# A cross-network and tower kernel: squares split through PSUM, a reordered opening, another assignment of product kinds

## The edit

- The squares: ScalarE writes the full-precision square into a PSUM bank (`acc0`, or `h1` for block 0) and no longer into the SBUF tile `zsq`, which is gone; VectorE's split reads it there. ScalarE makes the squares at item 4 and the copy of x at item 6 (before: both at 7), and both use `acc0`, one after the other. VectorE splits the squares at item 6 and makes the shifted products at item 7 (before: both at 10). TensorE's layer 0 stands behind item 6 (before: 9). The end of layer 0 on ScalarE stands at item 10 (before: 11).
- The kinds of the items: F / D / P go from 28 / 29 / 71 to 26 / 32 / 70, at other places. The items that are anywhere D or P go from 15 to 13, so the split weights are smaller.
- VectorE writes a low part ahead of the product of the same position, not behind it; its ring has 2 tiles (before 1), the ring of GpSimd's has 3 (before 4).
- The opening: the load of the split weights has its own semaphore; their low part is made half by VectorE and half by GpSimd, in front of the gathers of block 2; x is split from `x4` in SBUF with no copy in PSUM; 12 warm-up matmuls of fp32r stand where 2 of float32 stood, behind the gathers of block 0; replicated tiles are made and taken in another order; the copies of the replicated x of block 1 go out ahead of the store of block 2.

```diff
--- before.py
+++ after.py
@@ -57,9 +57,9 @@
...
 PICKED = FIELDS + SHIFTED
-REP_BY = "ADDAAAAA"
+REP_BY = "ADAAAAAA"
 REP_BANK = (6, 4)
-REP_AFTER_TILE = {0: 1, 2: 2}
+REP_AFTER_TILE = {0: 1, 1: 2}
@@ -73,10 +73,10 @@
 LATE_STEPS = 3
-KIND_FIRST = "FFFDPDDPPDDDPDDP"
-KIND_MIDDLE = "FFPDPFPDPPPDFPPD"
-KIND_LATE = "PFPPFPPDPPDPFPPD"
-KIND_LAST = "FFPPFPDPPDDPFPPD"
+KIND_FIRST = "FFFFFDPPPFPPFPDD"
+KIND_MIDDLE = "FFPDPDPDPPDPFPDP"
+KIND_LATE = "FFPPPDPPPDPPFDPP"
+KIND_LAST = "DDPPFPDPFDFPFDPD"
@@ -95,29 +95,32 @@
...
 CUT = tuple(it for it in ALL if any(of_kind(b, it, "DP") for b in range(STEPS)))
+W_LO_DVE = len(CUT) // 2
...
 HIGH_RING = 4
-LOW_RING = {"D": 1, "P": 4}
+LOW_RING = {"D": 2, "P": 3}
...
 PE_LOW_AFTER = {"D": 1, "P": 2}
-ACT_LAYER2 = 4
-ACT_X4 = 7
-ACT_LAYER1 = 17
-ACT_LAYER0 = [12] + [11] * (STEPS - 1)
+ACT_LAYER2 = 5
+ACT_SQ = 4
+ACT_X4 = 6
+ACT_LAYER1 = 16
+ACT_LAYER0 = [12] + [10] * (STEPS - 1)
...
 DVE_SUM2 = 9
-DVE_Z0 = [8] + [10] * (STEPS - 1)
+DVE_SQ = 6
+DVE_Z0 = [8] + [7] * (STEPS - 1)
 SQ_AFTER = 2
-PE_LAYER0 = [8] + [9] * (STEPS - 1)
+PE_LAYER0 = [8] + [6] * (STEPS - 1)
...
 EMB_RING = 4
-GATHER_AT = (0, 0, 4, 6, 6, 8, 13, 13)
-WARM = 2
+GATHER_AT = (0, 2, 4, 5, 5, 8, 11, 15)
+WARM = 12
@@ -152,7 +155,6 @@
...
         z0 = sb("z0", [P, KT0 - 1, TOK])
-        zsq = sb("zsq", [P, TOK])
@@ -163,8 +165,8 @@
         x_cut = z_lo["D"][:, 0, 0, :]
-        pick_shifted = z_lo["P"][:, 1, 0, 0:SHIFTED]
-        pick_rep = z_lo["P"][:, 2:4, :, :].rearrange("p a b t -> p (a b t)")
+        pick_shifted = z_hi[:, 1, 0, 0:SHIFTED]
+        pick_rep = z_hi[:, 2:4, :, :].rearrange("p a b t -> p (a b t)")
@@ -199,8 +201,8 @@
...
         ids_loaded, index_ready = sem("ids_loaded"), sem("index_ready")
-        w0_loaded, bias_loaded, w_loaded, top_loaded = (sem("w0_loaded"), sem("bias_loaded"), sem("w_loaded"),
-                                                        sem("top_loaded"))
+        w0_loaded, bias_loaded, top_loaded = sem("w0_loaded"), sem("bias_loaded"), sem("top_loaded")
+        w_cut_loaded, w_full_loaded = sem("w_cut_loaded"), sem("w_full_loaded")
@@ -243,11 +245,6 @@
...
             return order[-1 - ring] if len(order) > ring else None
-        def x4_bank(n):
-
-
-            return acc0 if n else h1
-
@@ -268,6 +265,11 @@
...
                 eng.wait_ge(hi_used, items_until(b, it))
+
+        def sq_bank(n):
+
+
+            return acc0 if n else h1
@@ -313,7 +315,9 @@
...
                 wait(sp, zsq_ready, n)
+                wait(sp, x4_ready, n - 1)
                 if n == 1:
+                    sp.wait_ge(x_cut_ready, 1)
@@ -357,19 +361,25 @@
...
             load_z0(1)
-            sp.wait_ge(w_lo_ready, 1)
+            sp.wait_ge(w_lo_ready, 2)
...
                 copy_rep(b + 1, 0)
+                if b == 0:
+                    copy_rep(b + 1, 1)
+                    copy_rep(b + 1, 2)
+                    copy_rep(b + 1, 3)
...
                     store_x(b + 2)
-                copy_rep(b + 1, 1)
+                if b:
+                    copy_rep(b + 1, 1)
...
                     load_z0(b + 2)
-                copy_rep(b + 1, 2)
-                copy_rep(b + 1, 3)
+                if b:
+                    copy_rep(b + 1, 2)
+                    copy_rep(b + 1, 3)
@@ -403,6 +413,11 @@
...
             for n in range(GATHER_AHEAD):
+                if n == 2:
+                    pool.wait_ge(w_hi_ready, 1)
+                    rest = slice(W_LO_DVE, len(CUT))
+                    pool.tensor_tensor(w_lo[:, rest, :, :], w_staged[:, rest, :, :], w_hi[:, rest, :, :].bitcast(F32),
+                                       ALU.subtract).then_inc(w_lo_ready, 1)
@@ -425,6 +440,7 @@
...
                     pe.wait_ge(z0_ready, 1)
+                    pe.wait_ge(sq_cut, 1)
@@ -515,22 +531,22 @@
...
                 mm.then_inc(m3_acc, 1)
-            pe.wait_ge(w0_summed, 1)
-            pe.wait_ge(x_stored[0], 16 * stored_parts(0))
+            pe.wait_ge(pick_ready, 2)
+            pe.wait_ge(gathered[0], 16 * GATHERS)
             for _ in range(WARM):
-                pe.matmul(acc1, w0_sb[:, 0, :], w0_sb[:, 0:4, :].rearrange("p k c -> p (k c)"), start=True, stop=True)
-            pe.wait_ge(pick_ready, 2)
+                pe.matmul(acc1, pick_rep[:, 0:P], pick_rep[:, 0:TOK], start=True, stop=True)
...
             replicated_fields(0)
+            pe.wait_ge(w0_summed, 1)
...
                 replicated_fields(p)
-            pe.wait_ge(w_loaded, 32)
+            pe.wait_ge(w_full_loaded, 16)
             pe.wait_ge(w_hi_ready, 1)
-            pe.wait_ge(w_lo_ready, 1)
+            pe.wait_ge(w_lo_ready, 2)
@@ -559,16 +575,22 @@
...
                 return act.activation(out_, in_, ACT.Relu, bias=b)
+            def take_squares(n):
+
+                act.wait_ge(x4_loaded, 16 * (n + 1))
+                wait(act, l0_done, n)
+                act.activation(zsq_cut[:, :], x4[:, :], ACT.Square)
+                wait(act, y0_ready, n)
+                act.activation(sq_bank(n), x4[:, :], ACT.Square).then_inc(zsq_ready, 1)
+
...
                 act.wait_ge(x4_loaded, 16 * (n + 1))
-                wait(act, y0_ready, n)
...
                     act.activation(x_cut, x4[:, :], ACT.Copy).then_inc(x_hi_ready, 1)
-                act.activation(x4_bank(n), x4[:, :], ACT.Copy).then_inc(x4_ready, 1)
-                wait(act, l0_done, n)
-                act.activation(zsq_cut[:, :], x4[:, :], ACT.Square)
-                act.activation(zsq[:, :], x4[:, :], ACT.Square).then_inc(zsq_ready, 1)
+                else:
+                    act.wait_ge(sq_cut, n + 1)
+                    act.activation(acc0, x4[:, :], ACT.Copy).then_inc(x4_ready, 1)
@@ -584,6 +606,9 @@
...
                 relu(h0[n % 2][0:HALF, :], acc0[HALF:P, :], bias_sb[HALF:P, 1:2]).then_inc(h0_ready, 1)
+                if n == 0:
+                    for p in (3, 4):
+                        take_replicated(p)
@@ -628,8 +653,8 @@
...
             act.dma_start(w0b_sb, w0b).then_inc(w0_loaded, 16)
-            act.dma_start(w_staged, w_cut.rearrange("i p m c -> p i m c")).then_inc(w_loaded, 16)
-            act.dma_start(w_full[:, :, :, :], w_whole.rearrange("i p m c -> p i m c")).then_inc(w_loaded, 16)
+            act.dma_start(w_staged, w_cut.rearrange("i p m c -> p i m c")).then_inc(w_cut_loaded, 16)
+            act.dma_start(w_full[:, :, :, :], w_whole.rearrange("i p m c -> p i m c")).then_inc(w_full_loaded, 16)
@@ -637,12 +662,14 @@
...
             act.activation(w_sq[:, :], w0_sb[:, KT0 - 1, :], ACT.Copy).then_inc(w_sq_hi_ready, 1)
-            act.wait_ge(w_loaded, 32)
+            act.wait_ge(w_cut_loaded, 16)
...
             take_x4(0)
+            take_squares(0)
             take_replicated(0)
+            take_replicated(2)
             end_layer0(0)
-            for p in (3, 4, 5, 6, 7):
+            for p in (5, 6, 7):
@@ -650,6 +677,8 @@
...
                         end_layer2(b - 2)
+                    if it == ACT_SQ and b + 1 < BLOCKS:
+                        take_squares(b + 1)
@@ -664,9 +693,8 @@
...
             def cut_fields():
-                dve.wait_ge(x4_ready, 1)
                 dve.wait_ge(x_hi_ready, 1)
-                dve.scalar_tensor_tensor(x_cut, x4_bank(0), bias_sb[:, 5:6], x_cut.bitcast(F32),
+                dve.scalar_tensor_tensor(x_cut, x4[:, :], bias_sb[:, 5:6], x_cut.bitcast(F32),
@@ -681,14 +709,14 @@
...
                 dve.wait_ge(z0_loaded, 16 * n)
-                dve.wait_ge(x4_ready, n + 1)
-                dve.tensor_tensor(z0[:, :, :], z0[:, :, :], x4_bank(n).unsqueeze(1).broadcast_to([P, KT0 - 1, TOK]),
+                dve.wait_ge(x4_ready, n)
+                dve.tensor_tensor(z0[:, :, :], z0[:, :, :], acc0.unsqueeze(1).broadcast_to([P, KT0 - 1, TOK]),
...
                 dve.wait_ge(zsq_ready, n + 1)
-                dve.scalar_tensor_tensor(zsq_cut[:, :], zsq[:, :], bias_sb[:, 5:6], zsq_cut[:, :].bitcast(F32),
+                dve.scalar_tensor_tensor(zsq_cut[:, :], sq_bank(n), bias_sb[:, 5:6], zsq_cut[:, :].bitcast(F32),
@@ -749,25 +777,26 @@
...
             dve.wait_ge(w_hi_ready, 1)
-            dve.tensor_tensor(w_lo[:, :, :, :], w_staged, w_hi[:, :, :, :].bitcast(F32),
+            first = slice(0, W_LO_DVE)
+            dve.tensor_tensor(w_lo[:, first, :, :], w_staged[:, first, :, :], w_hi[:, first, :, :].bitcast(F32),
...
                 first_shift_product(j)
-                if j == SQ_AFTER:
+                if j == 0:
                     cut_squares(0)
-            for p in (1, 2):
-                take_replicated(p)
+            take_replicated(1)
...
                 for it in ALL:
-                    if live(b, it):
-                        products(b, it)
...
                         low_part(*made)
+                    if live(b, it):
+                        products(b, it)
+                    if it == DVE_SQ and b + 1 < BLOCKS:
+                        cut_squares(b + 1)
...
                         shift_products(b + 1)
```

(1 more changed line is left out.)

## What the kernel has to compute

```python
e = stack([tbl_f[ids[:, f]] for f in range(32)], axis=1)      # (2048, 32, 16) float32
# cross network, three layers of 128 channels; x0 = e
h = x0
for i in range(3):
    z = (x0[:, :, None, :] * h[:, None, :, :]).reshape(B, 32 * G, 16)   # G = 32, then 64, 64
    y = relu(einsum('oc,bce->boe', W[i], z) + b[i][None, :, None])
    x_keep, h = (y[:, :64], y[:, 64:]) if i < 2 else (y, y)
    xs.append(x_keep)
z = sum(concatenate(xs, axis=1), axis=2)                      # (2048, 256)
h = concatenate([z, dense_ctx], axis=1)
h = maximum(h @ W_top1 + b_top1, 0)                           # 272 -> 512
h = maximum(h @ W_top2 + b_top2, 0)                           # 512 -> 256
y = h @ W_top3                                                # 256 -> 1
```

## Baseline

| what | value |
|---|---|
| time, median of 3 runs | 303.69 us (303.29 to 305.59) |
| the profiled execution's own time | 305.36 us |
| its span on the slowest core (core 3) | 303.6 us |
| spans and granted clocks, cores 0 to 3 | 301.2 to 303.6 us, 0.904 to 0.913 |
| spans and granted clocks, cores 4 to 7 | 293.0 to 300.0 us, 0.954 to 0.971 |
| busy on core 3 | PE 262.6, VectorE 244.0, GpSimd 235.0, ScalarE 167.4 us |
| VectorE product of an item, 128x1024 | x128, 1.21 us each |
| GpSimd low part (P), 128x1024 | x71, 2.40 us each |
| TensorE, items F / D / P | 28 / 29 / 71 |
| first product of step 0 starts | 38.68 us |
| last product ends | 285.7 us |

### Profiler output for the unedited kernel

The page is one execution under the profiler, slowest core; times in us unless marked ns, Lnnn a source line. Parts: engine busy times, 40 slices in busy tenths (PEclk is TensorE's granted clock), DMA queues, the critical chain, the costliest instruction groups (busy, mean ns, idle before and its releaser), DMA issues.

```text
span 303.6 us, 2686 instructions; the slowest of 8 cores (293.0 to 303.6 us)
## 1 busy us (share of the span) xinstructions
PE 262.6 (87%) x852; PEld 173.6 (57%) x852; DVE 244.0 (80%) x199; ACT 167.4 (55%) x199; POOL 235.0 (77%) x140
## 2 busy tenths in 40 slices
PE   0025979979589999999799989999999999999987
PEld 0012535546256675667466747676777667776764
DVE  0107667889999999999999999999899859879620
ACT  0434267567067625764376619771967197647513
POOL 5778724989959995999679986994699559997940
PEclk9999979999978889889998899888888889999999
DMA  5964767396778694869296829664766890000000
GB/s 106 251 130 97 131 172 263 68 369 140 209 204 353 144 289 116 338 141 302 55 386 144 252 76 359 179 202 144 212 262 164 293 321 2 3 0 1 0 0 2
DMA packets 26001, 52.21 MB, mean 172 GB/s; under 512 B 14561, under 2 KB 19058, under 8 KB 20610
## 3 DMA queue, kind: packets, MB, share of 16 engines
q1 hardware_dynamic: 20786, 48.06, 50.3%
q10 hardware_dynamic: 3152, 3.43, 4.3%
q0 software_dynamic: 2048, 0.53, 3.2%
HBM read 21.90 MB, written 0.75 MB: 75 GB/s over the span
## 4 chain that ended last, share of the span: by engine, by line
PE 55%; DVE 22%; DMA 9%; issue 7%; ACT 5%; POOL 1%; ACTq 1%; SPq 0%; DVEq 0%
PE psum L479 11%; PE psum L462 11%; PE psum L468 10%; PE psum L469 10%; DVE zsq_cut L691 7%; PE psum L442 6%; DMA w_full<-w_whole 5%; DVE z_cut L720 4%; DMA xrep<-source 3%; DVE z_lo_D L728 3%; DVE psum L720 3%; DVE z L685 2%; DVE z_whole L720 1%; PE psum L432 1%; ACT w_hi L641 1%
## 5 line engine op out<-in xcount | busy, mean ns | idle before, releaser
L396 POOL TENSOR_TENSOR z_lo_P<-z_cut,z_hi 128x1024 fp32r<-128x1024 f32 x71 | 168.4, 2397 | 39.5 <-ACT z_hi L615 38.5
L468 PE MATMUL psum<-z_hi,w_hi 128*128 128x512 f32 x200 | 93.4, 467 | 1.0 <-ACT y L560 0.6
L615 ACT ACTIVATE z_hi<-z_cut 128x1024 fp32r<-128x1024 f32 x71 | 73.6, 1054 | 36.3 <-DVE z_cut L720 29.1
L720 DVE TENSOR_TENSOR z_cut<-xrep,psum 128x1024 f32<-128x1024 f32 x71 | 84.7, 1210 | 4.6 <-ACT psum L560 3.3
L469 PE MATMUL psum<-z_hi,w_lo 128*128 128x512 f32 x200 | 83.1, 416 | 0.0
L385 POOL DMA_INDIRECT emb<-table,index_sb x64 | 66.1, 1032 | 14.8 <-issue 13.4
L462 PE MATMUL psum<-z_whole,w_full 128*128 128x512 f32 x112 | 59.7, 662 | 2.1 <-ACT y L560 2.1
L615 ACT ACTIVATE z_hi<-psum 128x1024 fp32r<-128x1024 f32 x29 | 29.7, 1025 | 38.3 <-DVE psum L720 34.9
L468 PEld LDWEIGHTS psum<-z_hi,w_hi 128*128 128x128 f32 x200 | 41.0, 205 | 16.7 <-issue 4.9
L479 PE MATMUL psum<-z_lo_P,w_hi 128*128 128x512 f32 x142 | 48.7, 426 | 0.4 <-POOL z_lo_P L396 0.4
L469 PEld LDWEIGHTS psum<-z_hi,w_lo 128*128 128x128 f32 x200 | 41.2, 206 | 13.5 <-issue 6.0
(11 more groups left out here) (46 smaller groups left out, 138.2 us busy)
## 6 DMA issues: line engine op xcount, KB each, us to landing
xrep<-source SPq DMA_DIRECT2D x28, 1024.0 KB, 6.4
source<-x_rows SPq DMA_DIRECT2D x14, 512.0 KB, 6.1
z<-x_rows SPq DMA_DIRECT2D x7, 1024.0 KB, 6.8
x<-x_rows SPq DMA_DIRECT2D x8, 256.0 KB
xrep<-w_cut ACTq DMA_DIRECT2D x1, 1920.0 KB, 13.4
emb<-table,index_sb POOLq DMA_INDIRECT x64, 5.0
w_full<-w_whole ACTq DMA_DIRECT2D x1, 768.0 KB, 15.7
x_rows<-emb SPq DMA_DIRECT2D x8, 64.0 KB, 5.0
```

The lines of the kernel that those rows point to most:

```text
L396: pool.tensor_tensor(z_lo["P"][:, slot(b, it, "P", LOW_RING["P"]), :, :], z_cut[:, slot(b, it, "P", CUT_RING), :, :], z_hi[:, slot(b, it, ...
L468: pe.matmul(acc, w_hi[:, w, m, :], z_hi[:, z, m, :], start=(first and m == 0), stop=False)
L615: act.activation(z_hi[:, slot(b, it, "DP", HIGH_RING), :, :], z, ACT.Copy).then_inc(hi_ready, 1)
L720: dve.tensor_tensor(z, xrep[:, n % 2, 2 * p:2 * p + 2, :], h.unsqueeze(1).broadcast_to([P, 2, TOK]), ALU.mult).then_inc(z_ready, 1)
```

## On the chip

The kernel now needs 3.7% less time.

| what | before | after |
|---|---|---|
| time, median of 4 runs | 304.07 us (303.29 to 305.59) | 292.7 us (292.36 to 294.02) |
| span of the slowest core | 303.6 us | 290.6 us (core 2) |
| spans of the cores | 293.0 to 303.6 us | 282.1 to 290.6 us |
| granted clocks of the cores | 0.904 to 0.971 | 0.922 to 0.948 |

The ratio is 0.963, with a 95% interval of 0.9569 to 0.9692: 11.4 us less. Some executions have the cores of one die at a lower clock and longer than the others; the ratios and the experiments' times leave these out, but the profiled execution before is one (cores 0 to 3 302.8 us at 0.909 by their median, cores 4 to 7 294.6 us at 0.960), so what is read from its core 3 is set beside its cores 4 to 6.

What follows compares the result with a forecast made beforehand. The prediction took VectorE to bound four middle steps, with TensorE next; from 303.7 us it took 13 for the steps, 1 for the late steps and 1 for the opening, added 2 for the tighter order: 291 us, 8 in 10 between 283 and 300.

Steps and rivals of the forecast that it cites:

- the long splits: VectorE's eight splits of the squares: held up by GpSimd, about 0.75 us each from PSUM, 23.4 us of VectorE removed.
- Three more D low parts: Three added D items on VectorE: 3.7 us given back, leaving VectorE with 19.7 us less.
- the opening: Start of the kernel: VectorE's 4.16 us for low weights cut to under half, split of x at risk; 1 us gained.
- the end would move less: End of the kernel: to move by less than VectorE's 19.7 us, since TensorE is next.
- step length: Four steps bounded by VectorE: from 31.9 to 28.6 us each at a TensorE clock of about 0.93, 13 us gained.
- the tighter order: Squares, copy of x and products, all on one bank within items 4 to 7: costs about 2 us.
- two F items fewer: Late steps, where TensorE is already full: two F items fewer save under 1 us.

## Looking back

### Why the prediction was right, and where its terms were off

**The cause.** The main cause of the gain is the place of one operand. VectorE's split of the squares read two SBUF tiles, and was held up while GpSimd ran its low parts. Eight splits took 29.4 us before and 6.0 us after, on one core. Before, every one of the 48 splits on the eight cores that met a low part of GpSimd took 1.08 us or more, and the 16 that met none 0.74 or 0.75 us; after, all 64 take 0.74 to 0.75 us, 47 of them beside such work of GpSimd. With nothing changed but the squares sent through PSUM (and what the shared bank demands: the copy of x two items later, the split one item earlier) the kernel took 0.961 of the time before (0.941 to 0.981); with the whole change but the squares left in SBUF it took 0.987 (0.970 to 1.003), against 0.9555 (0.951 to 0.960) for the whole change on a chip of similar clock. In that run with the squares in SBUF, steps with a split of about 3.6 us took 31.0 us or more, and steps of the cores whose splits took 0.74 to 0.81 us took 28.0 to 28.2 us. The Trainium skill, page "SBUF — State Buffer", section "Who interferes with whom", says that a VectorE instruction with two SBUF inputs contends with a GpSimd instruction that reads SBUF, and that one with at most one SBUF input, outside the 2-port modes, does not. The trace agrees with both: each begun 1.05 us into a low part of GpSimd, the split took 1.92 us from two SBUF tiles and 0.75 us from PSUM and one SBUF tile.

**The step that was read rightly.** The prediction took the long splits for waits, not work, because the shortest was 746 ns and because one ended 0.57 us behind GpSimd's run of three low parts. It put 23.4 us of VectorE away; 29.4 - 6.0 is 23.4 us. Three more D low parts cost 3.8 us, about as it said, and VectorE's busy time fell from 244.0 to 225.7 us, 18.3 us where it had 19.7; the rest is the opening, which it left out of this sum (the low weights 2.4 us less, the held-up split of x 3.7 us more). It also held that the end would move less, as TensorE was nearly full, and it did: 11.4 us. It forecast 291 us; 292.7 us was measured.

**The step length was mis-sized.** The prediction expected 31.9 to 28.6 us, 3.3 us less, for each of four steps, 13 us, from a TensorE clock of 0.93 once TensorE is full. Measured was 31.5 to 29.0 us, 2.5 us a step and 9.8 us in all. About half of what is missing is the fourth step, which was shorter before than the 31.9 us of the others: 30.4 us on this core, where its split took only 2.35 us, and 27.5 to 28.0 us on three cores with a higher clock. The other half is the clock: over 90 to 180 us it was 0.89 with TensorE busy for 90.00 of the 90 us, so by estimate a step of 29.0 us held 29.0 x 0.89 = 25.8 us of full-speed work. (1.00 is the level of 2.4 GHz; 0.89 is a mean below it, though TensorE never rested.) The work a step was nearly as forecast (26.6 us, less what one F item fewer saves); the clock wasn't. On those three cores the same four steps went from 124 to 116 us, 8 us. That the spans of the slowest cores fell by 13.0 us, the sum's own figure, is luck in part: the steps gave 9.8 us and all else 3.2 us, where the sum had 13 and, taken together, nothing. With the clock at 1.00, on another chip, VectorE was full instead (29.93 of 30 us).

**What the tighter order cost isn't settled.** 2 us were set aside for the squares, the copy of x and the products following one another on one bank. In the full steps it was cheap: VectorE waited 5.7 us in four waits for the copy of x, but TensorE waited only 0.9 us for the products, once. In step 0 it wasn't: with the squares of block 1 now at item 4, VectorE waited 5.1 us for them at 49.38 us, and TensorE then 2.4 us for the next high part. No run takes this apart. The views of the waits of core 2, with total, number and longest in us:

```profile
DVE z L713 <- ACT psum L593: 5.7, 4, 2.1
...
DVE zsq_cut L719 <- ACT psum L584: 5.1, 1, 5.1
...
PE psum L484 <- ACT z_hi L640: 2.4, 1, 2.4
...
PE psum L458 <- DVE z L713: 0.9, 1, 0.9
```

**The opening hid a loss that an average over cores wouldn't show.** The prediction counted 1 us gained and named the risk, that the split of x now reads SBUF alone beside GpSimd's share of the low weights. That is what happens, by chance of start: on four cores the split began first and took 0.75 to 0.77 us, on the other four it took 2.85 to 4.46 us. The first four began their products at 31.5 to 31.9 us, the others at 38.0 to 38.3 us (before the change 38.68 us on its slowest core, 36.4 to 41.0 us over all), and their spans were 282.1 to 284.2 and 285.9 to 290.6 us. The slowest core sets the time, so on it the new opening gained only 0.35 us. With GpSimd made to wait for that split, it took 0.75 us on all eight cores, and the ratio was 0.9448 (0.9381 to 0.9515) against 0.9555 (0.9513 to 0.9596) on another chip, intervals that just touch. The hold-up isn't the whole spread between cores: the split ended 3.9 to 4.9 us later on the held-up cores and their products began 6.1 to 6.9 us later, and in the two kernels without any hold-up (x split from PSUM, and GpSimd made to wait) three cores and one were still late at block 1's squares (54.8 to 57.6 us, the others 49.3 to 51.6), those on which VectorE had waited 7.2 to 8.0 us for ScalarE's square.

**The kinds.** The prediction counted under 1 us for two F items fewer in the late steps. They aren't there: by the kinds of the items, the three late steps have 3 F, 3 D and 10 P each before and after, and the F items go from steps 1 to 4, one each, while step 0 has two more. What the late steps gained on core 3 goes with the clock: the step after the four took 31.2 us before, with a clock of 0.81 over 210 to 240 us, and 29.0 us after, with 0.89 and then 1.00; on three cores with 0.96 to 1.00 before and 0.91 to 0.92 after it went from 27.0 to 27.2 us up to 28.9 us. With the old kinds in the changed kernel the ratio was 0.958 (0.943 to 0.972) against 0.9555: small, and not told apart from nothing.

**What stays open.** The earlier layer 0, the larger D ring and the low part ahead of its product weren't tried apart. With the squares alone at 0.961 (0.941 to 0.981) their share can't be stated. The four times before on the first chip, 303.3 to 305.6 us, are like the profiled execution's 305.36 us, in which half of the cores had a low clock, and their own clocks aren't on record, so 0.963 may hold some of the clock; 0.9555 comes from a chip on which the kernel before had 0.95 to 0.98. The 3.2 us outside the four steps weren't divided between opening and end.

### What to carry to other kernels

An instruction whose longest case is nine times its shortest at one shape is likely waiting inside itself, and the view gives it as busy: compare its end with the ends of GpSimd's instructions, and if they agree, move one SBUF operand of VectorE to PSUM. Then count the gain up to the engine that is next, at the clock that it gets when full. Look at every core: a race of two engines at the start can go one way on half of the cores, and one wait that fixes the winner can be worth more than it costs (here 0.9448 for 0.9555, at the edge of the noise).

### What the runs showed of the hardware

The hold-up is often not over with one GpSimd instruction, and not always longer. Before the change the split that began at 141.85 us waited through the rest of a run of three low parts, to 147.76 us. But the one at 233.54 us ended at 234.63, 0.55 us behind the first of two low parts, and then the second was the slow one: 2.86 us where others take 2.40. What decides between the two isn't shown. A gather alone doesn't hold the split up (before the change, 0.75 us at 53.39 us inside one). In the kernel with the squares in SBUF a split began at 98.48 us inside a gather, 0.63 us ahead of a low part at 99.11 us, and took 3.60 us; on another core one had 0.75 us before its low part began (93.23 and 93.98 us) and took 0.75.

It also works the other way for a gather. In this timeline of the kernel before, VectorE's low weights, 4.16 us from two SBUF tiles, run from 23.56 to 27.72 us, and the gather that GpSimd begins inside takes 4.54 us where its neighbours take 0.94:

```profile
22.78 0.95 POOL L385 DMA_INDIRECT emb<-table,index_sb  x1 [0.27 <-issue]
24.00 4.54 POOL L385 DMA_INDIRECT emb<-table,index_sb  x1 [0.27 <-issue]
28.81 0.94 POOL L385 DMA_INDIRECT emb<-table,index_sb  x1 [0.27 <-issue]
```

TensorE's clock fell while it was busy without a rest, not after one, and rose again so: 0.89 over 150 to 180 us and 1.00 over 210 to 240 us on core 2 after, busy for 30.00 us of both. In the chain of waits of the changed kernel's core 2, four matmuls of an F item take 2.10 us at one place and 1.72 us at another, a ratio of 0.82, both behind long dense stretches:

```profile
173.46 2.10 PE psum L478 x4
...
230.34 1.72 PE psum L478 x4
```

Before the change core 3 had a granted clock of 0.81 over 210 to 240 us, with TensorE busy for 30.00 of the 30 us. The Trainium skill, page "TensorE: Matmul & The Clock Gate", section "Part 1: The HAM clock gate", names a limiter that takes a die to 13/16 (0.81) of the 2.4 GHz level once three of its cores run dense matmuls. The figure agrees with these rows, but the limit isn't met everywhere: cores 4 to 7 of the same execution had 1.00 over 210 to 240 us, and on another chip the changed kernel had 1.00 on all eight cores over 120 to 150 us, with TensorE busy for 27.7 to 28.8 of 30 us, where the first chip gave 0.89 to 0.91. The time of the changed kernel was 292.7 us on the first chip and 285.0 us on the other, against 304.1 and 298.2 us of the kernel before.
